# Cross-attention and a routed feed-forward layer: one dense unit moved ahead of the sparse ones, gates and additions placed anew

### What is the reference?

```python
x = x + xattn(layernorm(x), ctx)         # 1024 tokens of 128; 16 heads of 8; 77 keys a batch
xt = layernorm(x)                        # (1024, 128)
logits = xt @ Wg                         # 8 experts, top 2
# gate1, gate2: softmax of the two best; w1 = gate1 / (gate1 + gate2 + 1e-9), w2 likewise
# pos1, pos2: place of the token in its expert's list; C = 512; keep = pos < C
xe = zeros((8, C, 128)); xe[idx1, pos1] += xt * keep1; xe[idx2, pos2] += xt * keep2
h = gelu(xe @ W1 + b1)                   # 128 -> 512, exact gelu
ye = h @ W2 + b2                         # 512 -> 128
out = x + ye[idx1, pos1] * (w1 * keep1) + ye[idx2, pos2] * (w2 * keep2)
```

### Which lines change?

The order of the units becomes (expert, half): (0,0), (1,0), (2,0), (0,1), (1,1), (2,1), then the sparse experts 3, 4, 5, 6, then (7,0), (7,1). Before, (2,1) stood behind the sparse ones. The inversion of the places, the root, the squares and the gates move to earlier steps; a result is added (or, of a sparse unit, copied for its scatter) three steps behind its turning instead of two; ScalarE makes the high part of each unit's fourth step up to unit 7; and one of the two products of the inversion's operand goes from GpSimd to VectorE.

```diff
--- before.py
+++ after.py
@@ -39,9 +39,9 @@
 AHEAD = 3
 
 
-FIRST_UNITS = [(0, 0), (1, 0), (2, 0), (0, 1), (1, 1)]
+FIRST_UNITS = [(e, h) for h in range(HALVES) for e in range(3)]
 SPARSE_EXPERTS = [3, 4, 5, 6]
-LAST_UNITS = [(2, 1), (7, 0), (7, 1)]
+LAST_UNITS = [(7, h) for h in range(HALVES)]
 SPARSE = len(SPARSE_EXPERTS)
 ORDER = FIRST_UNITS + [(e, None) for e in SPARSE_EXPERTS] + LAST_UNITS
 UNITS = len(ORDER)
@@ -249,12 +249,12 @@
 
 
 
-        CHOICE_AT, SECOND_AT, SPOTS_AT, CHUNKS_AT, ROWS_AT, ROOT_AT, GATES_AT, KEPT_AT = 5, 6, 7, 8, 11, 13, 16, 17
-        TANH_AT, SQUARE_AT, PLACE_AT, INVERT_AT = 11, 15, 6, 9
+        CHOICE_AT, SECOND_AT, SPOTS_AT, CHUNKS_AT, ROWS_AT, ROOT_AT, GATES_AT, KEPT_AT = 5, 6, 7, 8, 11, 12, 13, 14
+        TANH_AT, SQUARE_AT, PLACE_AT, INVERT_AT = 11, 13, 6, 8
         WARM_UP = 7
 
 
-        DVE_HIGH, DVE_HIGHS_FROM = HCH - 1, 4
+        DVE_HIGH, DVE_HIGHS_FROM = HCH - 1, 8
 
 
         def expert_of(m):
@@ -275,7 +275,7 @@
         XE_LOW_AT = {n + 3: m for n, m in XE_TURN_AT.items()}
         COPY_OUT_AT = {HCH * (m + 1) + 2: m for m in range(UNITS - 1)}
         TURN_AT = {max(KEPT_AT - 2 + 2 * m, HCH * (m + 1)): m for m in range(UNITS - 1)}
-        COMBINE_AT = {min(n + 2, STEPS - 1): m for n, m in TURN_AT.items()}
+        COMBINE_AT = {min(n + 3, STEPS - 1): m for n, m in TURN_AT.items()}
         LOGITS_LAG = 5
         OUT_TILES = [(0, HT), (HT, HT + 2), (HT + 2, TILES)]
 
@@ -453,7 +453,8 @@
                 .then_inc(wg_done, 1)
             nc.gpsimd.tensor_copy(upper_bf[:], C("upper")).then_inc(upper_set, 1)
             link(nc.gpsimd.iota(small_i[:, 0:CHOICES], [[P, CHOICES]], base=-ROWS, channel_multiplier=0))
-            link(nc.gpsimd.tensor_copy(row_base[:], small_i[:, 0:CHOICES]))
+            nc.gpsimd.tensor_copy(row_base[:], small_i[:, 0:CHOICES]).then_inc(ends_set, 1)
+            pool.wait_ge(ends_set, 1)
             link(nc.gpsimd.iota(small_i[:, 0:SLOT_CHUNKS], [[P, SLOT_CHUNKS]], base=P - int(FAR),
                                 channel_multiplier=0))
             nc.gpsimd.tensor_copy(chunk_end[:], small_i[:, 0:SLOT_CHUNKS]).then_inc(ends_set, 1)
@@ -510,10 +511,6 @@
             flat3 = "p j n e -> p (j n e)"
             nc.gpsimd.tensor_scalar(row_parts[:, 0].rearrange(flat3), in_chunk[:].rearrange(flat3), token[:, 0:1], 1.0,
                                     ALU.mult, ALU.mult).then_inc(parts_done, 1)
-            nc.gpsimd.tensor_tensor(row_parts[:, 1], in_chunk[:],
-                                    row_base[:].unsqueeze(1).unsqueeze(3)
-                                    .broadcast_to([P, SLOT_CHUNKS, CHOICES, SPARSE]), ALU.mult)\
-                .then_inc(parts_done, 1)
 
             split_w2(5)
 
@@ -912,7 +909,7 @@
 
             def chunks_of_choices():
 
-                dve.wait_ge(ends_set, 2)
+                dve.wait_ge(ends_set, 3)
                 at = r_pm[:].rearrange("p c (t e) -> p (c t) e", e=EXPERTS)[:, :, SPARSE_EXPERTS[0]:SPARSE_EXPERTS[-1] + 1]
                 link(nc.vector.tensor_tensor(
                     below[:, 1:], at.unsqueeze(1).broadcast_to([P, SLOT_CHUNKS, CHOICES, SPARSE]),
@@ -921,6 +918,11 @@
                                         below[:, 1:].rearrange("p j n e -> p (j n e)"),
                                         below[:, :SLOT_CHUNKS].rearrange("p j n e -> p (j n e)"), ALU.subtract)\
                     .then_inc(chunks_done, 1)
+                dve.wait_ge(chunks_done, 1)
+                nc.vector.tensor_tensor(row_parts[:, 1], in_chunk[:],
+                                        row_base[:].unsqueeze(1).unsqueeze(3)
+                                        .broadcast_to([P, SLOT_CHUNKS, CHOICES, SPARSE]), ALU.mult)\
+                    .then_inc(parts_done, 1)
                 dve.wait_ge(spots_set, 1)
                 nc.vector.tensor_tensor(spot_of, spot[:], r_mod[:].unsqueeze(1).broadcast_to([P, P, CHOICES]),
                                         ALU.is_equal).then_inc(spots_done, 1)
```

### What does the profiler show before the change?

The page is one execution under the profiler, slowest core; times in us unless marked ns, Lnnn a source line. Parts: engine busy times, 40 slices in busy tenths (PEclk is TensorE's granted clock), DMA queues, the critical chain, the costliest instruction groups (busy, mean ns, idle before and its releaser), DMA issues.

```text
span 144.6 us, 2960 instructions
## 1 busy us (share of the span) xinstructions
PE 125.4 (87%) x1053; PEld 95.4 (66%) x1053; DVE 106.4 (74%) x227; ACT 90.0 (62%) x169; POOL 96.2 (67%) x140
## 2 busy tenths in 40 slices
PE   6967779759999998999989938989999999999960
PEld 2335647648787876878758726868777878778730
DVE  1459786979999856828885588879695766758593
ACT  4155425432453569649886947685949779797980
POOL 8657989986796784280086777779947776571350
PEclk9999999999999999999999999999999999999998
DMA  4995003553242413112002133238001000000904
GB/s 88 276 348 173 0 7 73 145 150 113 57 109 77 111 58 92 36 36 77 0 0 73 54 54 43 52 46 46 0 0 36 26 28 26 3 9 25 261 17 133
DMA packets 15789, 10.69 MB, mean 74 GB/s; under 512 B 1456, under 2 KB 14384, under 8 KB 15776
## 3 DMA queue, kind: packets, MB, share of 16 engines
q1 hardware_dynamic: 14464, 8.67, 20.8%
q0 software_dynamic: 1024, 1.49, 7.0%
q10 hardware_dynamic: 288, 0.37, 1.1%
HBM read 7.39 MB, written 3.74 MB: 77 GB/s over the span
## 4 chain that ended last, share of the span: by engine, by line
PE 30%; POOL 28%; DVE 16%; issue 12%; ACT 4%; POOLq 0%; DVEq 0%
POOL w_lo L472 7%; POOL Xb L523 6%; PE score L1044 4%; PE bank L1044 4%; PE bank L1046 4%; PE score L1045 4%; PE score L1046 4%; PE bank L1045 4%; POOL w_hi L469 3%; DVE shifted L773 3%; POOL X L523 3%; POOL xrow L487 2%; DVE mx L762 2%; DVE h_lo L815 2%; PE bank L1283 2%
## 5 line engine op out<-in xcount | busy, mean ns | idle before, releaser
L815 DVE TENSOR_TENSOR h_lo<-score,h_hi 128x512 fp32r<-128x512 f32 x48 | 32.6, 687 | 11.9 <-ACT h_hi L632 11.5
L625 ACT ACTIVATE score<-score,pb 128x512 f32<-128x512 f32 x48 | 31.7, 661 | 13.9 <-PE score L1046 12.8
L611 ACT ACTIVATE probs<-bank 128x512 f32<-128x512 f32 x24 | 13.5, 596 | 23.6 <-PE bank L1115 23.6
L632 ACT ACTIVATE h_hi<-score 128x512 fp32r<-128x512 f32 x41 | 24.5, 599 | 1.3
L472 POOL TENSOR_TENSOR w_lo<-w_raw,w_hi 128x512 fp32r<-128x512 f32 x16 | 20.6, 1286 | 1.3
L543 POOL DMA_INDIRECT mixed_rows<-xn,row_of x16 | 15.9, 991 | 8.3 <-DVE xn L971 4.3
L1044 PE MATMUL bank<-h_hi,w_lo 128*128 128x512 f32 x48 | 19.4, 404 | 1.1 <-DVE h_lo L815 1.1
L1046 PE MATMUL bank<-h_hi,w_hi 128*128 128x512 f32 x48 | 18.9, 394 | 0.0
L1045 PE MATMUL bank<-h_lo,w_hi 128*128 128x512 f32 x48 | 18.8, 392 | 0.0
L1115 PE MATMUL bank<-cst,shifted 128*128 128x128 f32 x96 | 13.5, 277 | 0.7 <-ACT probs L611 0.7
L1044 PE MATMUL score<-x_hi,w_lo 128*128 128x512 f32 x32 | 13.8, 432 | 0.0
(11 more groups left out here) (165 smaller groups left out, 262.0 us busy)
## 6 DMA issues: line engine op xcount, KB each, us to landing
w_raw<-in_w SPq DMA_DIRECT2D x16, 256.0 KB, 2.8
x_rows<-xrow SPq DMA_DIRECT2D x17, 64.0 KB, 1.6
mixed_rows<-y_sb SPq DMA_DIRECT2D x4, 256.0 KB, 5.2
shifted<-mixed_rows SPq DMA_DIRECT2D x4, 256.0 KB, 3.8
X<-in_x SPq DMA_DIRECT2D x2, 256.0 KB, 4.6
mixed_rows<-xn,row_of POOLq DMA_INDIRECT x16, 2.2
out<-X SPq DMA_DIRECT2D x1, 256.0 KB, 2.3
out<-X SPq DMA_DIRECT2D x2, 128.0 KB, 1.8
```

The source lines that it names most:

```text
L625: nc.scalar.activation(score[:, r, :], score[:, r, :], ACT.Gelu, bias=B("b1")[:, at:at + 1]).then_inc(gelu_done, 1)
L632: nc.scalar.activation(h_hi[:, r, :], score[:, r, :], ACT.Copy).then_inc(h_hi_done, 1)
L815: nc.vector.tensor_tensor(h_lo[:, r, :], score[:, r, :], h_hi[:, r, :].bitcast(f32), ALU.subtract).then_inc(h_done, 1)
```

### How long did it take before?

| what | value |
|---|---|
| median of 3 runs | 148.09 us (147.11 to 148.1) |
| the profiled execution's own time | 146.8 us |
| its span in the profile | 144.6 us |
| granted TensorE clock over the span | 0.995 |
| PE busy | 125.4 us (87%) |
| VectorE (DVE) busy | 106.4 us (74%) |
| ScalarE (ACT) busy | 90.0 us (62%) |
| GpSimd (POOL) busy | 96.2 us (67%) |
| PE idle in the feed-forward part, longest first | 2.2 us before L1273, 1.1 us before L1044 by DVE's low part, 0.9 us before L1044 "issue" |

### What was predicted before the run?

The prediction saw two chains ending almost together, full TensorE and the sparse results' return, with TensorE then waiting for the return: 148.1 + 7.1 (later return) - 2.0 (TensorE's gain) - 0.9 (shorter return) = 152.3 us, range 149.9 to 154.5.

### Faster or slower?

Run time went up by 2.6%.

The changed kernel takes 151.44 us (median of 4 runs, 150.93 to 152.56) against 148.09 us for the kernel before (147.11 to 149.21): ratio 1.0264, 95% interval 1.02 to 1.0328, slower. Ratios here are taken over the fast runs alone and differ a little from the quotient of the two medians (1.023 here). The profiled execution took 151.05 us, with a span of 149.0 us; before it was 146.8 us and 144.6 us.

The account below looks back on a forecast made before the run.

Parts of the forecast that it names:

- The two ends: End of kernel: TensorE's chain and the sparse results' return end almost together, TensorE under a microsecond ahead; afterwards it waits.
- One unit less to hide the return: Kernel's end: only two dense units left behind the last sparse unit, which ends 6.1 us later in the order.
- the copy a step later: Last sparse unit's copy: a step later adds 1.5 us less most of its 0.60 us wait, about 1.0 us.
- TensorE gains about 2.0 us: TensorE: the 2.24 us wait and 0.9 us of short waits go, against an allowance of 1.1 us.
- The waits of 0.47 us: TensorE, where VectorE makes gathered rows' low part behind an addition: waits fall from three to one, saving 0.9 us.
- The allowance of 1.1 us: Set against TensorE's gain: inversion waits right behind the places, and gates formerly worked out during the gather's wait delay low parts.
- The gather's wait of 2.24 us: TensorE's wait for the first gathered rows: goes, because they are needed one dense unit later.
- The return shrinks by 0.9 us: From copy's end to last addition, 16.0 us before: shrinks by 0.9 us since ScalarE and VectorE have nothing else to do.
- The sum on the median: Whole kernel: 148.1 + 7.1 - 2.0 - 0.9 = 152.3 us; slower by over 1% given a chance of 0.87.

### Why was the prediction right?

The main cause of the slowdown is the order of the units. The rows of the last sparse unit have to be copied, scattered by four indirect DMAs, loaded back, gated and added before the last dense unit's addition, which took 15.4 to 16.0 us from the end of the copy in all six kernels traced; the changed kernel starts this return 4.9 us later (130.17 instead of 125.24 us), and its order leaves two dense units behind it instead of three. The old kernel with nothing but the new order took 150.45 us against 147.07 us (ratio 1.0199, 1.0119 to 1.028); the changed kernel with the old order put back took 145.99 us (0.9888, 0.9809 to 0.9966). Copying and adding one step sooner in the changed kernel moved the start of the return and the last addition with it (0.95 and 0.99 us) although TensorE ended 0.8 us later; leaving out the last scatter of the changed kernel gave back 5.4 us of span.

Point by point:

- *The two ends lie close together before, and TensorE will wait for the return afterwards.* Right. Before, the last unit was turned on TensorE by 140.90 us and its addition started at 141.23 us; in the changed kernel TensorE's last expert matmul ends at 136.61 us, and it stands idle for 8.06 us before it turns the last unit.
- *One unit less to hide the return costs 6.1 us, and the copy a step later about 1.0 us.* Right: the distance between copy and turning grew by 1.18 us, and taking the step back moved the copy 0.95 us forward.
- *TensorE gains about 2.0 us.* The sum was nearly right (2.34 us), its terms less so. The waits of 0.47 us at the sparse units' first matmuls all went, not two of three as forecast (with the order alone two of the three stayed), and each was worth 0.63 us from start to start of matmuls (0.86 us where 0.23 is usual). The allowance of 1.1 us for the moved inversion and gates was too small: TensorE waited 1.58 us instead of 0.67 us around the inversion and another 0.77 us at the second turning back.
- *The gather's wait of 2.24 us goes because the rows are needed a unit later.* The new order removes it, alone as well. But it isn't the only way: with the old order and all the rest of the change it was gone too, since TensorE had been held up before it (by the inversion and a stretch at a lower clock), had turned back two more results, and came to the rows only at 86.76 us, where in the old kernel it waited for them until 85.64 us. The gain of the order and that of the other parts overlap: once the 6.1 us of the dense unit placed ahead are left aside, the last sparse unit is turned 2.1 us sooner with the order alone, 1.8 us sooner with the other parts alone, and 2.3 us sooner with both. That the rest of the change was, on its own, a gain of about 1% is what I had not seen.
- *The return shrinks by 0.9 us because ScalarE and VectorE are free.* It shrank by 0.5 us. The reason was right: in the kernel before, ScalarE's gates started at 137.09 us directly behind its own gelu and high part; in the changed kernel they waited 6.04 us for the loads. But free engines help little where the time is in the DMAs: from the last scatter's issue to the load's issue 2.2 us, and 3.1 us more to the first gate. The Trainium skill, "DMA: Bandwidth & Descriptors", in its section "Anatomy of one DMA — SWDGE (gpsimd) path", puts a fixed cost of about 2 us on each DMA of GpSimd whatever its size, most of it the confirmation that the data has landed; the trace agrees on the size, with 2.10 us for the last scatter; how much of it is the confirmation, no run here shows.
- *The sum on the median.* I forecast 4.2 us; the span grew by 4.4 us, and the medians differ by 3.35 us. The terms were each 0.2 to 0.4 us off (the copy's step 1.18 instead of 1.0 us, TensorE's gain 2.34 instead of 2.0, the return's 0.51 instead of 0.9) and partly cancelled, which is luck. The rest is the base: the profiled execution of the kernel before took 146.8 us, 1.3 us under its median, that of the changed one 151.05 us, 0.4 us under, so a difference between two traces was laid on a median that its trace didn't stand for. The interval of the ratio, 1.02 to 1.0328 of 148.09 us, is 3.0 to 4.9 us; it holds the 3.35 as well as the 4.2 and 4.4 us, so the runs don't tell them apart.

ScalarE, with the fourth high parts, is busier in the changed kernel (9.36 of 10 us between 100 and 110 us, 7.45 before), but TensorE waits for nothing from 90 to 130 us. Busy time in that stretch (PE, PEld, DVE, ACT, POOL, granted clock, DMA share, GB/s), of the changed kernel:

```profile
100.00:110.00 10.00, 10.00 (x50) 7.92 (x49) 6.21 (x12) 9.36 (x16) 6.29 (x7) 1.00 0.11 6
```

and of the kernel before:

```profile
100.00:110.00 10.00, 9.53 (x50) 7.62 (x49) 7.71 (x18) 7.45 (x13) 7.56 (x8) 1.00 0.15 7
```

How much each of the other parts contributes to their common gain was not tried.

### What carries over to other kernels?

Work that ends in a round trip through memory needs its whole length of other work behind it: measure the trip from its first instruction to its last user (here 16 us), measure how much work is left behind (three units of 6.1 us, less a tail), and put nothing ahead of it that uses up the slack, here about 0.4 us (with the order alone the return started 3.97 us later, the last addition 3.58 us). Removing stalls upstream of a bound tail pays only by how much sooner the tail starts, so it doesn't pay to place 6.1 us of work ahead of the tail to fill a stall of 2.2 us. When several changes go in together, put each large one back alone: here the parts other than the order were together a gain of 1%, hidden under the order's loss, which was 2% alone.

### What did the runs show of the hardware?

In the changed kernel with the old order put back, the clock granted to TensorE fell right behind the 1.58 us wait at the inversion; in the changed kernel itself, with a wait of the same length, it did not. The two stretches, of the kernel with the old order first (PE busy, granted clock, DMA share, GB/s), then of the changed one:

```profile
75.10:78.70 3.60, 3.60 (x13) 0.54 0.25 73
```

```profile
75.10:78.70 3.60, 3.60 (x27) 1.00 0.18 54
```

At 0.54 a matmul of 512 columns starts every 0.42 to 0.43 us (75.17, 75.58, 76.00, 76.43 us), at 1.00 every 0.23 us: these belong to the levels of 1.2 and 2.4 GHz. The Trainium skill, "TensorE: Matmul & The Clock Gate", in Part 1 on the clock gate, gives 426.7 ns and 215.7 ns for the two; the trace agrees at the lower level, and at the upper one it shows 0.23 us. Two more traces have this wait: with the additions two steps behind the turning (1.58 us) the clock fell too, to 0.61 from 74 to 78 us; without the last scatter (1.57 us) it stayed at 1.00. So the same wait was followed by a fall in two traces out of four, one with each order of the units; why in these stays open. At the end of the changed kernel the clock fell as well (0.63 from 137 to 144.6 us, while TensorE stood idle, and 0.50 behind it), and the four turnings took 1.11 us instead of 0.81 us; that delayed little, as the additions ended only at 145.6 us.
